# Cross attention: the products with V in two bursts of two key tiles instead of four bursts of one

### What is the reference?

```python
def _L0_xattn_ref(query, key, value, adj, mask, Wq, bq, Wk, bk, Wv, bv, Wo, bo):
    ...
    scores = jnp.einsum('bhqd,bhkd->bhqk', Q, K) / jnp.sqrt(jnp.float32(D))
    scores = scores + adj[None, None, :, :]
    scores = jnp.where(mask == 0, jnp.float32(-jnp.inf), scores)
    weights = jax.nn.softmax(scores, axis=-1)
    out = jnp.einsum('bhqk,bhkd->bhqd', weights, V)
    ...
x = x + _L0_xattn_ref(_layernorm(x, axis=-1), ctx_1024, ctx_1024, ...)
```

### What does the change do?

The table of steps at which a burst is issued goes from four steps with one tile of keys each to two steps with two each. All four tiles now fall into the group right after, at steps 6 and 14; at step 6 the burst stands ahead of the transposes of `oT`. Sizes, buffers and the other engines' programs are as they were.

```diff
-        PV_AT = (7, 11, 15, 3)
+        PV_AT = {6: (0, 1), 14: (2, 3)}
...
-                    back = 1 if jj >= PV_AT[0] else 2
-                    if jj in PV_AT and not (first and q < back) and q - back < NQUAD:
-                        pq, kt = q - back, PV_AT.index(jj)
-                        if kt == 0:
-                            wait_copied(pe, b, pq * QU + QU - 1)
-                            pe.wait_ge(v_in[pq % 2], (2 * b + pq // 2 + 1) * 16 * TT)
-                            if not (first and pq < 1):
-                                pe.wait_ge(oT_done, b * NQUAD + pq)
-                        for h in range(QUAD):
-                            last = nc.tensor.matmul(...)
-                        if kt == TT - 1:
-                            last.then_inc(pv_done, 1)
+                    if jj in PV_AT and not (first and q < 1) and q - 1 < NQUAD:
+                        pq = q - 1
+                        for kt in PV_AT[jj]:
+                            if kt == 0:
+                                wait_copied(pe, b, pq * QU + QU - 1)
+                                pe.wait_ge(v_in[pq % 2], (2 * b + pq // 2 + 1) * 16 * TT)
+                                if not (first and pq < 1):
+                                    pe.wait_ge(oT_done, b * NQUAD + pq)
+                            for h in range(QUAD):
+                                last = nc.tensor.matmul(...)
+                            if kt == TT - 1:
+                                last.then_inc(pv_done, 1)
                     if jj == 6 and not (first and q < 2) and q - 2 < NQUAD:
                         pe.wait_ge(oT_done, b * NQUAD + q - 1)
```

More of the change, by code:

```diff
@@ L635, in pe_steps @@
                         last.then_inc(turned, 1)
-                    back = 1 if jj >= PV_AT[0] else 2
-                    if jj in PV_AT and not (first and q < back) and q - back < NQUAD:
-                        pq, kt = q - back, PV_AT.index(jj)
-                        if kt == 0:
-                            wait_copied(pe, b, pq * QU + QU - 1)
-                            pe.wait_ge(v_in[pq % 2], (2 * b + pq // 2 + 1) * 16 * TT)
-                            if not (first and pq < 1):
-                                pe.wait_ge(oT_done, b * NQUAD + pq)
-                        for h in range(QUAD):
-                            last = nc.tensor.matmul(acc[32 * h:32 * h + 32], v[:, pq % 2, h, kt, :],
-                                                    pT[:, pq % 2, h, :, kt, :], start=kt == 0, stop=kt == TT - 1,
-                                                    tile_position=(0, 32 * h))
-                        if kt == TT - 1:
-                            last.then_inc(pv_done, 1)
+                    if jj in PV_AT and not (first and q < 1) and q - 1 < NQUAD:
[7 more added lines that the diff above has]
+                            for h in range(QUAD):
+                                last = nc.tensor.matmul(acc[32 * h:32 * h + 32], v[:, pq % 2, h, kt, :],
+                                                        pT[:, pq % 2, h, :, kt, :], start=kt == 0, stop=kt == TT - 1,
+                                                        tile_position=(0, 32 * h))
+                            if kt == TT - 1:
+                                last.then_inc(pv_done, 1)
                     if jj == 6 and not (first and q < 2) and q - 2 < NQUAD:
```

### What does the profiler show before the change?

The page is one execution under the profiler, slowest core; times in us unless marked ns, Lnnn a source line. Parts: engine busy times, 40 slices in busy tenths (PEclk is TensorE's granted clock), DMA queues, the critical chain, the costliest instruction groups (busy, mean ns, idle before and its releaser), DMA issues. The chain is left out here.

```text
span 2138.7 us, 40039 instructions
## 1 busy us (share of the span) xinstructions
PE 1752.9 (82%) x10124; PEld 1026.5 (48%) x10125; DVE 1385.2 (65%) x3928; ACT 1037.2 (48%) x2062; POOL 510.3 (24%) x668
## 2 busy tenths in 40 slices
PE   5774599999969957888889889878739699999987
PEld 3442244444445534555445445447715355555544
DVE  4554577777625547778778778764444388888845
ACT  0222266666644537788778788763412122222221
POOL 0001211122213321210220220205427411221156
PEclk8986699999989978999999999999859899999999
DMA  4999554555436644332432432328712111111165
GB/s 130 204 216 197 99 97 91 92 96 99 68 102 205 213 152 76 76 91 59 88 77 56 91 88 53 79 57 261 252 61 66 55 57 56 54 54 58 42 208 156
DMA packets 427895, 231.72 MB, mean 108 GB/s; under 512 B 286820, under 2 KB 401900, under 8 KB 427756
## 3 DMA queue, kind: packets, MB, share of 16 engines
q1 hardware_dynamic: 406452, 162.23, 32.3%
q0 software_dynamic: 21376, 68.70, 11.0%
HBM read 150.69 MB, written 79.76 MB: 108 GB/s over the span
## 5 line engine op out<-in xcount | busy, mean ns | idle before, releaser
L723 ACT ACTIVATE xa_prob<-xa_neg,xa_nmax 128x512 f32<-128x512 f32 x512 | 356.9, 722 | 124.0 <-DVE xa_nmax L676 123.0
L676 DVE CUSTOM_DVE_ANT_0 xa_neg<-xa_sc,xa_bias 128x512 f32<-128x512 f32 x512 | 342.8, 687 | 89.1 <-PE xa_sc L623 74.2
L633 PE MATMUL xa_ptp<-k_ident,xa_prob 128*128 128x128 f32 x2048 | 321.3, 281 | 0.9 <-ACT xa_prob L723 0.6
L623 PE MATMUL xa_sc<-xa_ks,xa_qs 96*128 96x512 bf16 x512 | 204.1, 399 | 100.3 <-DVE xa_nmax L676 52.6
L984 DVE CUSTOM_DVE_ANT_0 sa_neg<-sa_sc,kf_causal 128x128 f32<-128x128 f32 (+3 forms) x512 | 232.6, 488 | 70.1 <-PE sa_sc L918 63.1
L633 PEld LDWEIGHTS xa_ptp<-k_ident,xa_prob 128*128 128x128 f32 x2048 | 249.3, 145 | 49.0 <-issue 5.7
L1018 ACT ACTIVATE sa_pT<-sa_st 128x512 f32<-128x512 f32 (+3 forms) x512 | 204.7, 439 | 131.6 <-PE sa_st L946 92.3
L1998 PE MATMUL ex_hp<-xk_w,ex_xgT 128*128 x576 | 261.3, 597 | 0.0
L709 ACT COPY xa_pT<-xa_ptp 128x512 f32<-128x512 f32 x320 | 183.2, 573 | 0.0
L918 PE MATMUL sa_sc<-sa_ks,sa_qs 96*128 96x128 bf16 (+3 forms) x512 | 154.4, 314 | 19.4 <-DMA sa_ks<-scratch_parts 17.9
L623 PEld LDWEIGHTS xa_sc<-xa_ks,xa_qs 96*128 96x128 bf16 x512 | 50.0, 98 | 238.2 <-DVE xa_nmax L676 152.1
(11 more groups left out here) (240 smaller groups left out, 2922.8 us busy)
## 6 DMA issues: line engine op xcount, KB each, us to landing
scratch_qkv<-ps_qkv SPq DMA_DIRECT2D x32, 384.0 KB, 3.4
scratch_parts<-ps_parts POOLq DMA_DIRECT2D x32, 384.0 KB, 3.4
scratch_parts<-pc_parts POOLq DMA_DIRECT2D x32, 384.0 KB, 2.6
scratch_ys<-ex_ysb SPq DMA_DIRECT2D x72, 128.0 KB, 1.7
ps_src<-scratch_qkv SPq DMA_DIRECT2D x128, 64.0 KB, 3.4
xa_mask<-in_mask_Bx1xSxS_ik_dram SPq DMA_DIRECT2D x8, 1024.0 KB, 9.3
rt_raw<-in_L_ffn_w_dram SPq DMA_DIRECT2D x16, 512.0 KB
sa_qs<-scratch_parts SPq DMA_DIRECT2D x32, 192.0 KB, 2.9
```

The lines of the kernel that those rows point to most:

```text
L623: nc.tensor.matmul(sc[:, j % NSC], qs[:, q % 2, h, t * P:(t + 1) * P], ks[:, q % 2, h], start=True, stop=True).then_inc(sc_done, 1)
L633: last = nc.tensor.transpose(ptp[:, i % NPT, kt * P:(kt + 1) * P], prob[:, i % NP_, kt * P:(kt + 1) * P], k["ident"][:])
L676: nc.vector.tensor_tensor_reduce(out=neg[:, j % NA], in0=sc[:, j % NSC], in1=bias[:, t], scale=-1.0, scalar=HUGE, op0=ALU.add, op1=ALU.min ...
L723: nc.scalar.activation(prob[:, j % NP_], neg[:, j % NA], ACT.Exp, bias=nmax[:, j % NM:j % NM + 1], scale=-1.0).then_inc(prob_done, 1)
```

### How long did it take before?

| what | value |
| --- | --- |
| time, median of 3 runs | 2132.13 us (2131.95 to 2138.07) |
| profiled execution, its own time / its span | 2140.33 us / 2138.7 us |
| PE, DVE, ACT busy, share of the whole span | 82%, 65%, 48% |
| in the stretch 1000 to 1350 us: L723, L709, L729 on ACT | 200.7, 103.0 and 10.2 us busy, 288 units of L723 |
| same stretch: ACT L723 waited for DVE L676 | 64.6 us in 99 waits |
| same stretch: DVE L676 waited for PE L623 | 45.7 us in 86 waits |
| same stretch: PE L623 waited for the load of `ks` | 14.6 us in 5 waits |
| same stretch: POOL L595 waited for the load of `mask` | 28.7 us in 5 waits |
| same stretch: DVE L670 waited for POOL L595 | 16.8 us in 14 waits |
| same stretch: DVE L670, the bias of a tile | 0.693 us each, four per batch |
| same stretch: the queue's V loads (L546) waited for PE L646 | 216.2 us in 18 waits |

### What was expected?

No engine was taken as full; TensorE, VectorE and ScalarE pass units round, losing a little at each interruption. Groups at +51 us and changes of batch at -28 us summed to +23 us: 2155 us, range 2118 to 2188.

### Did it help?

Run time went up by 1.5%.

| | kernel before | changed kernel |
| --- | --- | --- |
| median | 2132.31 us (4 runs, 2131.95 to 2138.07) | 2166.16 us (4 runs, 2160.59 to 2168.57) |
| ratio, 95% interval | 1 | 1.0149 [1.0122, 1.0175] |
| profiled execution, its own time / span | 2140.33 / 2138.7 us | 2168.57 / 2166.7 us |
| first to last score product of the stage | 808.8 to 1422.9, 614.1 us | 810.2 to 1449.6, 639.4 us |
| one group inside a batch, mean of 22 | 17.72 us | 18.85 us |

What follows compares the result with a forecast made beforehand.

Steps and rivals of the forecast that it cites:

- +51 us for the groups: Groups of 16 units: double bursts cost 1.0 to 2.3 us more each, 1.6 likeliest, times 32 groups.
- -28 us for the changes of batch: Seven changes of batch: products ending earlier release the loads sooner, giving back 4 us each.
- the second microsecond of a double burst: Twice per group: buffered VectorE work covers about 0.5 us as before, so the second of 2.0 us is paid in full.
- the worse: Step 6: burst waits for the acc copy (0.50 us idle), then 2.0 us products and 0.5 us transposes precede scores.
- the two score buffers: Between TensorE and VectorE: they hide half of a 1.0 us single-tile burst, VectorE standing still for 0.46 us.
- the products' end at step 14 instead of step 3: Change of batch: products end some 5 us earlier, and the queue of V, mask, Q and K loads hangs on it.
- all but the four bias additions: Change of batch: of 7.2 us excess, about 3 us is bias additions (0.69 us each); the other 4 us should go.
- The way to the other side: ScalarE absorbs most of the long bursts: 32 x 0.5 - 28 = -12, 2120 us; faster by over 0.3% had chance 0.21.

### Why was the prediction right, with two terms mis-sized?

The kernel became 34 us slower (2132.3 to 2166.2 us, ratio 1.0149 [1.0122, 1.0175]); 2155 us was forecast, +23 us, from +51 us for the groups and -28 us for the changes of batch.

**The main cause.** Two key tiles in one burst keep TensorE from the next score product for 1.9 us instead of 1.0 us, at step 6 for 2.4 us with the transposes of oT, and ScalarE runs out of rows to work on: its idle time in a group (16 units) inside a batch went from 1.80 to 3.04 us, and the group from 17.65 to 18.84 us. With nothing else altered than the double bursts split into single ones (steps 6, 9, 12, 14 instead of 6 and 14) a group was back at 17.71 us, ScalarE's idle time at 1.80 us, and the kernel took 2123.4 us, some 40 us less than the changed kernel and 0.26% less than the one before (ratio 0.9974 [0.9962, 0.9987]).

**The groups: right in direction and kind, somewhat too large.** 1.0 to 2.3 us more per group was forecast, 1.6 likeliest; it was 1.1 to 1.2 us. The forecast had the second microsecond of a double burst paid in full at both places. A second tile in the burst takes TensorE 0.86 us (1.92 instead of 1.06 us), not 1.0. At step 6 that was indeed paid in full: against single bursts at the same places VectorE's stop grew from 1.87 to 2.73 us and ScalarE's from 0.73 to 1.59 us. At step 14 the step failed: VectorE's stop grew from 1.06 to 1.48 us, ScalarE's only from 0.60 to 0.97 us, less than half of the 0.86 us. There ScalarE had exponentials and copies for 2.2 us from the start of the double burst, and for 1.7 us from that of the single one. With only the burst at 14 split the kernel took 2150.3 us and a group 18.60 us: by the length of a group a fifth of the loss is at step 14, the rest at step 6, which the forecast had named as the worse.

**What covers a burst: not settled.** The forecast put it to the two score buffers. A third one, taken from the four buffers of the transposes, gave 2172.9 us, because TensorE then waited 83 us for copies; transposes four units behind the scores instead of three left ScalarE's stop at step 14 at 0.79 us. The trace shows that one score was left for VectorE when the burst at step 14 began, but no run shows the stop gone with more scores ahead.

**The changes of batch: the loads came sooner, the gain was put much too large.** It was forecast that the products' end at step 14 instead of step 3 would let mask, Q and K of the next batch go out some 5 us sooner, and that this gives back 4 us each time, 28 us in all, against the 1.6 us that the double bursts cost there as in any group. The V load went out 6.5 us sooner relative to the group, and the 3.04 us wait for the keys was gone. But a change of batch became only 0.44 us shorter (25.07 to 24.63 us), 3 us in all. With single bursts and the same early release it was 23.06 us. So the early loads are worth about 2.0 us, not 4, and 1.6 us of that is taken back by the double bursts; a change of batch varies by 1 us and more within one execution, and by the medians the 2.0 us is rather less. The step that failed is the taking of all but the four bias additions for the load's doing. VectorE works on four biases and four row minima in turn there; with the loads early TensorE waits for VectorE instead, four times 0.7 to 1.9 us in the changed kernel and 0.7 to 1.4 us with single bursts. And the first burst of the new batch stays slow, for TensorE's clock falls all the same. Granted clock and busy time by stretch (PE, PEld, DVE, ACT, POOL, PEclk, DMA share, GB/s), first the kernel before, then the changed one:

```profile
1184.00:1188.00 4.00, 3.63 (x28) 2.00 (x26) 3.41 (x11) 3.41 (x7) 0.35 (x1) 1.00 1.05 304
1188.00:1192.00 4.00, 1.72 (x13) 0.58 (x12) 1.87 (x6) 2.74 (x5) 2.04 (x2) 1.00 0.71 169
1192.00:1196.00 4.00, 2.83 (x15) 1.96 (x15) 2.53 (x5) 1.20 (x2) 3.92 (x2) 0.79 0.00 1
1196.00:1200.00 4.00, 3.84 (x15) 1.53 (x16) 2.73 (x7) 1.92 (x3) 3.25 (x2) 0.50 0.00 0
```

```profile
1201.00:1205.00 4.00, 3.68 (x32) 1.90 (x30) 3.42 (x10) 3.97 (x8) 3.85 (x3) 1.00 0.18 46
1205.00:1209.00 4.00, 2.53 (x19) 1.60 (x15) 2.70 (x5) 1.85 (x4) 3.84 (x3) 1.00 0.36 36
1209.00:1213.00 4.00, 1.98 (x11) 1.22 (x12) 3.28 (x9) 2.13 (x4) 0.04 (x1) 0.92 0.77 193
1213.00:1217.00 4.00, 3.29 (x13) 2.43 (x13) 3.42 (x10) 3.02 (x6) 0.00 (x0) 0.50 0.01 1
```

In the kernel before the granted clock fell to 0.50 (1.2 of 2.4 GHz) after a stretch with TensorE busy 1.72 of 4 us. In the changed kernel, with no wait for a load, it was busy for 2.53 and 1.98 of 4 us in the stretches before, and the clock fell to 0.50 as well, so that the double burst, in which it rose again, took 2.71 instead of 1.92 us. With single bursts it fell to 0.52. The Trainium skill, in TensorE: Matmul & The Clock Gate, Part 1, says that the gate gives either half or full clock, by how busy the engine has been of late; the 0.50 and 1.00 here agree, and the values between are stretches that hold both.

**The sum.** The forecast added 32 groups at +1.6 us (+51 us) and 7 changes of batch at -4 us (-28 us). Counted in the same way, the traces give 32 x 1.13 = +36 us, and for a change of batch, which holds double bursts too and would by itself be 1.13 us longer, but became 0.44 us shorter, 7 x -1.57 = -11 us. Both terms were too large and of opposite sign, 15 us too much on one side and 17 on the other, so that the total came closer (+23 forecast; +25 in the stage and +28 in the span by the traces, +34 by the medians) than its parts deserve; that is luck. The way to the other side, a group that costs only 0.5 us more while each change of batch gives back 4 us, didn't occur: ScalarE absorbed a part of the burst at step 14 and nothing of the one at step 6, and a change of batch gave back 1.6 us beside the cost of its double bursts.

### What carries over to other kernels?

In a chain in which TensorE feeds VectorE and VectorE feeds ScalarE, look for the longest piece of other TensorE work between two of its feeding products: here 1.9 us at a time instead of 1.0 us cost 1.1 us per group of 16 units, though the same products were done. The engine directly behind the burst can stand still for longer than the group lost: VectorE's stops grew by 1.65 us, ScalarE's, at the end of the chain, by 1.24 us, the group by 1.19 us. So price such a change by the stops at the end of the chain.

A semaphore that marks the end of a piece of work may also release a queue of loads; moving that end earlier can be had without the rest, as single bursts ending at step 14 show (0.26% less time than the kernel before). When a wait for a load ends last at some place, price its removal by what would end last without it, and not by the whole excess of that place over an undisturbed one.

### What was not expected of the hardware?

TensorE's granted clock fell to 0.50 at a change of batch without any long wait: single waits of 1.87, 0.80 and 0.82 us for VectorE came before it, in 8 us of which TensorE was busy for 4.51 us. Taking away the 3.04 us wait for a load in front had not kept the clock up; with single bursts and early loads it fell too, to 0.52.
